# One-hot masks of the last counting stage: the 128-wide half made on GpSimd, the 392-wide half on VectorE

**Profile.** One profiled execution on the slowest core, in us unless ns is written; L12 is line 12 of the kernel. 1 busy time (PEld: TensorE's weight loads), 2 busy tenths in 40 slices (PEclk: granted clock), 3 DMA queues, 4 the chain that ended last, 5 costly groups with the idle time before them and its releaser, 6 DMA issues. The chain is left out here.

```text
span 6390.1 us, 101303 instructions
## 1 busy us (share of the span) xinstructions
PE 4663.8 (73%) x23608; PEld 3863.1 (60%) x23609; DVE 3954.5 (62%) x9155; ACT 2023.7 (32%) x3608; POOL 2653.7 (42%) x2520
## 2 busy tenths in 40 slices
PE   5566666665566666665435766199999999999997
PEld 2344544442244444443115655199999999999996
DVE  4588888882567776766667777644444465444443
ACT  0222222221144444444520000144444443334332
POOL 0377777750077766663000000044444443334432
PEclk7799999997766666665556565599999999999999
DMA  0344434330266666664102332333333443323332
GB/s 20 97 114 115 115 114 115 112 91 21 82 174 176 170 167 165 166 164 117 60 27 79 95 95 81 86 148 141 147 146 147 149 171 125 121 109 139 134 125 81
DMA packets 539821, 751.09 MB, mean 118 GB/s; under 512 B 57983, under 2 KB 437278, under 8 KB 539614
## 3 DMA queue, kind: packets, MB, share of 16 engines
q1 hardware_dynamic: 456382, 517.43, 24.2%
q0 software_dynamic: 83232, 231.06, 13.5%
HBM read 586.87 MB, written 161.41 MB: 117 GB/s over the span
## 5 line engine op out<-in xcount | busy, mean ns | idle before, releaser
L2029 PE MATMUL ps<-moving,parts 128*128 128x384 f32 (+1 forms) x11662 | 2024.6, 333 | 78.3 <-POOL moving L1967 41.7
L2029 PEld LDWEIGHTS ps<-moving,parts 128*128 128x128 f32 x11662 | 1961.1, 189 | 111.0 <-issue 42.0
L1967 POOL CAST moving<-counts 128x1152 fp32r<-128x1152 uint8 (+1 forms) x833 | 944.3, 1134 | 2451.8 <-PE ps L2029 1248.1
L528 POOL DMA_INDIRECT arena<-table_kv,arena x1664 | 1687.1, 1014 | 662.2 <-issue 451.9
L2092 ACT ACTIVATE moving<-counts 128x1152 fp32r<-128x1152 uint8 (+1 forms) x714 | 727.4, 1023 | 908.2 <-PE ps L2029 898.8
L2235 DVE CAST moving<-counts 128x1152 fp32r<-128x1152 uint8 (+1 forms) x476 | 620.0, 1303 | 629.3 <-PE ps L2029 629.3
L291 ACT ACTIVATE counted<-ps 128x392 uint8<-128x392 f32 x1568 | 722.7, 499 | 359.3 <-DVE slots L272 183.3
L282 PE MATMUL ps<-by_place,by_lo 128*128 128x392 bf16 x1568 | 629.5, 524 | 149.5 <-DVE by_place L252 137.4
L272 DVE TENSOR_TENSOR slots<-slots,counted 128x196 uint16 x1568 | 409.4, 261 | 449.7 <-issue 206.0
L914 PE MATMUL ps<-arena 128*128 128x132 f32 x1664 | 394.8, 409 | 190.9 <-DVE arena L942 146.8
L814 PE MATMUL ps<-ident,arena 128*128 128x128 f32 x832 | 187.3, 365 | 433.7 <-DVE arena L540 422.9
(11 more groups left out here) (291 smaller groups left out, 4554.6 us busy)
## 6 DMA issues: line engine op xcount, KB each, us to landing
counts<-adjacency SPq DMA_DIRECT2D x105, 2352.0 KB, 8.5
adjacency<-slots SPq DMA_DIRECT2D x784, 98.0 KB
edge_values<-arena SPq DMA_DIRECT2D x208, 256.0 KB, 2.9
arena<-edge_values SPq DMA_DIRECT2D x208, 256.0 KB, 3.1
arena<-table_kv,arena POOLq DMA_INDIRECT x1664
counts<-adjacency SPq DMA_DIRECT2D x14, 1568.0 KB, 6.4
table_kv<-arena POOLq DMA_DIRECT2D x14, 896.0 KB, 4.7
rest<-table_norm SPq DMA_DIRECT2D x60, 192.0 KB, 5.7
```

Of the source, the lines that this page charges most:

```text
L528: pool.indirect_dma_start(m.ring4[r][:, k * 2 * D:(k + 1) * 2 * D], None, table, bass.IndirectOffsetOnAxis(m.src[:, j * HALF + k:j * HALF ...
L1967: pool.tensor_copy(to, of).then_inc(by_pool, 1)
L2029: mm = pe.matmul(m.bank(g % 2, n * P), d.parts[SOURCE[u]][:, s + q, t_, :], moving[:, q * n * P:(q + 1) * n * P], start=(s + q == 0 and t_ ...
```

**Old kernel.**

| | us |
|---|---|
| median of 3 runs | 6377.26 (6375.24 to 6387.42) |
| profiled execution | 6391.85 |
| its span in the trace | 6390.1 |
| VectorE busy in the span | 3954.5 |
| GpSimd busy in the span | 2653.7 |
| stretch 3060 to 3250 (inside `count_rest`): VectorE busy | 131.02 of 190 |
| same stretch: TensorE busy | 87.92 |
| same stretch: ScalarE busy | 93.97 |
| same stretch: GpSimd busy | 0.00 |

**Reference program.**

```python
agg = jax.ops.segment_sum(x[src], dst, num_segments=x.shape[0])
```

**Patch.** In `count_rest` alone, `by_lo` of every group but the stage's first is written by GpSimd: it copies the four columns of `lo` of the group from f16 to a small f32 tile, waits for the copy, and then compares `fours` (128 values, every fourth element) with each of the four columns as a per-partition scalar, writing every fourth element of `by_lo`. VectorE keeps `by_place`. TensorE waits for both. GpSimd may write a buffer when the products of the group two before it are done. The stages of attention keep `count_hot`, both masks on VectorE.

```diff
@@ -1710,7 +1710,27 @@
 
     first = AT_GROUPS + SC_GROUPS
     assert first % 4 == 0 and (WGROUPS - first) % 4 == 0
-    with Phase(nc, "ce", "done") as (block, done):
+    with Phase(nc, "ce", "lo_hot fetched begun") as (block, lo_hot, fetched, begun):
+        lo_now = m.small[:, 0:2 * HALF].rearrange("p (a k) -> p a k", k=HALF)
+
+        @block.gpsimd
+        def _(pool):
+            def lo_hots(c, r, n):
+                wait(pool, lo_hot, n - 1)
+                pool.tensor_copy(lo_now[:, r % 2], ct.lo[:, ds(c * HALF, HALF)]).then_inc(fetched, 1)
+                pool.wait_ge(fetched, n + 1)
+                pool.wait_ge(ct.product, (c - 1) * HALF)
+                pool.sem_inc(begun, 1)
+                for k in range(HALF):
+                    op = pool.tensor_scalar(ct.by_lo[:, r % 2, :, k], ct.fours[:, 0:P, k], lo_now[:, r % 2, k:k + 1], None,
+                                            ALU.is_equal)
+                op.then_inc(lo_hot, 1)
+
+            for c in range(first + 1, first + 4):
+                lo_hots(c, c, c - first - 1)
+            with pool.Fori(first // 4 + 1, WGROUPS // 4) as i:
+                for r in range(4):
+                    lo_hots(4 * i + r, r, 4 * i + (r - first - 1))
 
         @block.vector
         def _(dve):
@@ -1718,7 +1738,9 @@
 
             def group(c, r, last=False):
                 if not last:
-                    count_hot(dve, ct, c + 1, r + 1)
+                    wait(dve, ct.product, c * HALF)
+                    dve.tensor_tensor(ct.by_place[:, (r + 1) % 2], ct.fours, copies(ct.place[:, ds((c + 1) * HALF, HALF)], 1, WIDE),
+                                      ALU.is_equal).then_inc(ct.hot, 1)
                 to, of = ct.to(dve, regs, c)
                 count_stored(dve, ct, c, r)
                 for k in range(HALF):
@@ -1734,10 +1756,16 @@
 
         @block.tensor
         def _(pe):
-            with pe.Fori(first // 4, WGROUPS // 4) as i:
+            def products(c, r):
+                wait(pe, lo_hot, c - first)
+                for k in range(HALF):
+                    count_product(pe, m, ct, c, r, k, r % 2 * HALF + k, UNROLL)
+
+            for c in range(first, first + 4):
+                products(c, c)
+            with pe.Fori(first // 4 + 1, WGROUPS // 4) as i:
                 for r in range(4):
-                    for k in range(HALF):
-                        count_product(pe, m, ct, 4 * i + r, r, k, r % 2 * HALF + k, UNROLL)
+                    products(4 * i + r, r)
 
         @block.scalar
         def _(act):
```

**Forecast.** VectorE was taken to set the last stage's pace, its sequencer the bound in the loop. 10 us saved (76 x 0.12 us plus 4 x 0.3 us) against 12 us lost to shared memory access gave 6380 us, range 6355 to 6425.

**Effect.** New time over old: 1.0034, so close to no change.

With the change the kernel takes 6402.89 us (median of 9 runs, 6396.88 to 6407.03) against 6380.03 us before (9 runs): ratio 1.0034, 95% interval 1.0023 to 1.0044. It is 22.9 us slower.

What follows compares the result with a forecast made beforehand.

Steps and rivals of the forecast that it cites:

- the sequencer's share: In the last stage's loop on VectorE: one register operation and one issue of by_lo leave the path, 0.1 to 0.15 us a group.
- By_lo's full 0.33 us leaves the path: Strongest way to faster: GpSimd's short reads fit the gaps, 26 us saved, 6351 us; faster by over 0.2% given 0.25.
- GpSimd's comparisons take 0.2 to 0.35 us each and fit into 3 us.: On GpSimd, each group: four comparisons and one small copy, 0.2 to 0.35 us each estimated from its casts, fit 3 us.
- The slow side: Strided comparisons of 0.5 us on GpSimd would give 6430 us; slower was given 0.36.
- The engines wait for each other's access to memory: GpSimd's reads against VectorE's two-input operations: 0.05 to 0.3 us lost per group, likeliest 0.15, 12 us given back.
- the side that had been given 0.36: Whole kernel: the outcome slower, with chance 0.36, against 0.39 for within 0.2% and 0.25 for faster by over 0.2%.
- The likeliest case: Whole kernel: 10 us saved on VectorE against 12 us given back, 6380 us; within 0.2% was given 0.39.

**Why the time went up, and what was right and wrong in the prediction.**

The main cause: in the last stage GpSimd became the engine that everything waits for. The change had moved one of a group's two one-hot masks, by_lo, to it. Its chain for a group is 2.93 us of its own (four comparisons, a copy, the wait for the copy), and the other mask, VectorE's by_place, a 0.97 us instruction with two inputs in memory, stops it once in each group, which costs 0.63 us on average. Together that is 3.56 us a group where VectorE alone took 3.31 us; over 80 groups the stage grew from 265.2 to 284.7 us, and the kernel from 6380.03 to 6402.89 us. With by_place replaced by an instruction of the same 0.97 us that has one input, the stage fell to 269.0 us with GpSimd's work untouched, and GpSimd had some 0.5 us of slack in each group. With one copy for four groups in GpSimd's chain instead of one a group, and all else kept, it fell to 270.0 us and the kernel to 1.0016 of the one before. By these figures GpSimd's own work would fit: 2.93 us is below 3.31, and only the sum with the stops is above it.

The Trainium skill ("SBUF — State Buffer", section "Who interferes with whom") says that a VectorE instruction with two inputs in SBUF contends with a GpSimd instruction that reads SBUF, and that `tensor_reduce` on this chip never does. The traces agree: in the kernel with the two-input by_place the longest comparison is 1553 ns, in the one with the reduction 902 ns, at medians of 782 and 785. The runs change the operation and its types together with the number of inputs, so that the number is the reason rests on the sentence of the Trainium skill.

Point by point:

- "VectorE sets the pace, and of by_lo's 0.42 us only the sequencer's share, 0.1 to 0.15 us a group, leaves the path; 10 us saved." The mechanism was right (the sequencer hides nearly all of by_lo), and the term still too large. With by_lo left out and nothing in its place the kernel took 6377.21 us against 6379.56 us, ratio 0.9998 (0.9989 to 1.0008), and the stage 263.9 us, 1.3 us less. The distance from the first mask to the first add stayed at 1.55 us, because the sequencer's first table read began 0.11 us sooner and went from 344 to 443 ns. The change had next to nothing to win.
- "By_lo's full 0.33 us leaves the path, 26 us", the way to a faster kernel: refuted by the same run. VectorE's idle time before the first add grew from 0.29 to 0.64 us a group.
- "GpSimd's comparisons take 0.2 to 0.35 us each and fit into 3 us." This is the step that failed. They take 0.78 us (undisturbed, one ends every 0.62 us), so that GpSimd's own work is 2.93 us of a group and leaves no room for a stop of 0.63 us. The estimate came from casts of 128x1152 in another stage, which take 1149 ns: 1.0 ns an element, against 6.1 ns an element here. With neighbouring values instead of a stride a comparison still takes 0.60 us. An estimate per element from a long instruction of another operation says little about a short one. The slow side had been named, with comparisons of 0.5 us and 6430 us, but without saying how they come to it; at 0.78 us the time is 6403, and what counts is the 0.62 us from one to the next.
- "The engines wait for each other's access to memory; 0.05 to 0.3 us lost per group, by adds that meet GpSimd in the 0.22 us gaps." That the engines stop each other was right, the direction that counts wrong. The row it came from, VectorE operations of 1384 ns at the median, has VectorE waiting for a long cast; its 425 ns is an operation of 128x256, and an unhindered one of 128x384 took 0.56 us. In this stage the adds did grow, from 261 to 326 ns on average, but VectorE had idle time around them: they were waiting for moves whose products waited for GpSimd. What counted is the other direction, the long two-input by_place standing in front of GpSimd.
- "6380 us, range 6355 to 6425." The time lies in the range, slower by 0.34%, on the side that had been given 0.36. The likeliest case, saving and loss cancelling at 10 and 12 us, did not come: about 1 us was saved, about 20 us lost. The forecast had VectorE setting the pace throughout; that the time lies in the range although GpSimd set it is in good part luck.

The stage's 19.5 us come from two profiled executions, which as a whole differ by only 16.5 us (6391.85 and 6408.33), and the medians by 22.9 us. The interval of the ratio goes from 14.7 to 28 us (1.0023 and 1.0044 of 6380), so neither 3 us needs a cause.

**What to carry to other kernels.**

Before work is moved to an idle engine, ask what the relieved engine waits for next: here the instruction taken away stood in front of a wait of the sequencer for table reads, and the wait grew by what the instruction had taken. A helper engine must fit into the period with its stops included, and a stop can be a large part of the other engine's longest two-input instruction: here 0.63 us of 0.97, once a group. Leaving the work out altogether is the cheapest first experiment, since it gives what the move can bring at best: here 1.3 us.

**What the runs showed of the hardware that was not expected.**

- A comparison of 128x128 f16 values with a per-partition scalar on GpSimd takes 782 ns with a stride of four elements and 601 ns with neighbouring ones, yet in a row one ends 0.62 or 0.58 us after the other; four strided ones end after 2.64 us.
- A copy of 128x4 values on GpSimd took 0.19 us alone and 0.82 us beside VectorE's two-input by_place: the size of the helper's instruction doesn't protect it.
- A register load of VectorE's sequencer from a table in memory takes 344 ns at the median (341 to 350) with both masks issued ahead of it, and 443 ns (341 to 498) when by_place alone was issued just before it. The reason stays open.
